# A transformer layer on one core: the weights' stage moved into attention's prologue, the batch change moved into two rounds

## The chip, the cores and the metric

The kernel runs on one core of one Trainium2 chip. The metric is the device time of one execution in microseconds (us). The kernel before takes 3903.04 us, the median of 3 runs (3902.7 to 3904.28).

TensorE (PE in the profile) multiplies and transposes; its weight loads are PEld. VectorE is DVE, ScalarE is ACT, GpSimd is POOL. SyncE (SP) issues the DMAs. Each engine takes its instructions strictly in the order of its own program and waits on semaphores that the others raise.

## The reference

One layer with B = 4 batches of S = 1024 tokens, D = 512, and H = 16 heads (here: 8 pairs of heads):

```python
x = x + attention(layernorm(x))           # the part that this change touches
x = x + expert_ffn(layernorm(x))          # router, 32 experts with 4 chosen, a shared expert

# attention(x):
q = rmsnorm((x @ wq) per head, q_norm_w);      latent = x @ w_kv_down
k = rmsnorm(rope(latent @ w_k_rope | latent @ w_k_nope), k_norm_w);   q = rope(q)
p = softmax(causal(q k^T / sqrt(128)))
out = (p @ (latent @ wv)) @ wo
```

All is float32. A product runs as three passes over a number split in two parts (`mm3`): "hi" is a copy rounded to float32r, made by ACT, and "lo" is the rest, original minus hi, made by DVE or POOL.

## The kernel before

Five stages follow one another, each with its own block of engine programs: `prepare_weights`, `attention`, and the three of the expert part (`ffn_tokens`, `dispatch`, `experts`). The change touches the first two; in the third it only merges four semaphores into one, with the same order of work.

**`prepare_weights` (lines 57 to 141).** For each of the 8 pairs of heads SP loads 2560 columns of weights (1280 for query and key, "wqk"; 256 for `wv`, 1024 for `wo`). ACT makes hi of all (L102), DVE lo (L111), TensorE multiplies `wv` with `wo` (six 512-column passes), ACT and DVE split the product (L104, L114), and POOL stores hi and lo of wqk and of the product in DRAM.

**`attention` (lines 262 to 845).** It works in rounds: one round is one pair of heads of one batch, so there are 32. A round has 16 steps (8 tiles of 128 rows, 2 heads). Each step writes scores of one tile and head, takes the maximum and the exponential, transposes the probabilities, and at written-out steps multiplies them with the latent ("values") and with the product of `wv` and `wo` ("out", "late_out"). The same round projects queries and keys for the next round ("project" 0 to 7 at steps 1 to 12, then POOL's norm and rope, then "turn_qk" at steps 4 to 15). What each step contains, and its order on each engine, is written out by hand in `attention_bodies` (L186): every entry is a kind of work and a number, and each engine's `step` function walks the list. Rounds 2 to 7 of a batch are one hardware loop over the body `regular`; the first and last are unrolled.

- Before a batch, its 1024 rows must be layer-normed and transposed: "stats" (DVE, and POOL's reciprocal root, L495 and L498), "normal" (POOL, L504: `x_in` to `xn`), "turn_x" (four transposes, L783, then ACT's hi at L540 and DVE's lo at L629), "lat" (the latent, 12 passes of 512 columns) and "turn_lat". In the `prologue` this is done for batch 0; for the other three it is done inside the last round of the batch before (`batch_end`), which therefore projects later than other rounds do (`late_project_at`, `late_turn_qk_at`).
- The weights of a round come from the first stage's DRAM copies, hi and lo apart (`load_wqk`, L415, issued when "project" 7 of the round is filled; `load_wvo`, L420).
- The eight-bank PSUM is cut into two scores slots, two "turn" banks for transposes and two "misc" banks for products. Each pair is used in turn: a transpose waits until the use two before it has been read by ACT and DVE.

Of the kernel before, what the change touches and what calls it, by code (L numbers as in the profile page):

```python
# [34 lines left out]
WO = 2 * D  # L35

# [20 lines left out]
def prepare_weights(nc, attn_w, w_hi_dram, w_lo_dram):  # L57


    WIDE = WQK + WV + WO  # L60
    with ExitStack() as ctx:
        def sb(name, shape, dt):
            return ctx.enter_context(nc.sbuf_tensor(name, shape, dt))

        def sem(name):
            return ctx.enter_context(nc.semaphore(name))

        raw = sb("pw_raw", [P, 2, WIDE], F32)
        hi = sb("pw_hi", [P, 2, WIDE], F32R)
        lo = sb("pw_lo", [P, 2, WIDE], F32R)  # L70
        vo_hi = sb("pw_vo_hi", [P, 2, 2, D], F32R)
        vo_lo = sb("pw_vo_lo", [P, 2, 2, D], F32R)
        vo_ps = ctx.enter_context(nc.psum_tensor("pw_vo_ps", [P, 2, 2, BANK], F32))
        loaded = [sem("pw_loaded0"), sem("pw_loaded1")]
        hi_done, lo_done = sem("pw_hi_done"), [sem("pw_lo_done0"), sem("pw_lo_done1")]
        vo_filled, vo_hi_done, vo_lo_done = sem("pw_vo_filled"), sem("pw_vo_hi_done"), sem("pw_vo_lo_done")
        stored = [sem("pw_stored0"), sem("pw_stored1")]
        STORES = 4 * 16

        def wv_of(x, s, h):  # L80
            return x[:, s, WQK + h * DL:WQK + (h + 1) * DL]

        def wo_of(x, s, h):
            return x[:, s, WQK + WV + h * D:WQK + WV + (h + 1) * D]

        block = ctx.enter_context(nc.Block())

        @block.sync
        def _(sp):
            with sp.Fori(0, PAIRS // 2) as g:  # L90
                for s in range(2):
                    sp.wait_ge(lo_done[s], g)
                    sp.dma_start(raw[:, s, :], attn_w[bass.ds(2 * g + s, 1)].rearrange("o p n -> (o p) n")) \
                      .then_inc(loaded[s], 16)

        @block.scalar
        def _(act):
            with act.Fori(0, PAIRS // 2) as g:
                for s in range(2):
                    act.wait_ge(loaded[s], 16 * g + 16)  # L100
                    act.wait_ge(stored[s], STORES * g)
                    nc.scalar.activation(hi[:, s, :], raw[:, s, :], ACT.Copy).then_inc(hi_done, 1)  # L102
                    act.wait_ge(vo_filled, 2 * g + s + 1)
                    nc.scalar.activation(vo_hi[:, s], vo_ps[:, s], ACT.Copy).then_inc(vo_hi_done, 1)  # L104

        @block.vector
        def _(dve):
            with dve.Fori(0, PAIRS // 2) as g:
                for s in range(2):
                    dve.wait_ge(hi_done, 2 * g + s + 1)  # L110
                    nc.vector.tensor_tensor(lo[:, s, :], raw[:, s, :], hi[:, s, :], ALU.subtract) \  # L111
                      .then_inc(lo_done[s], 1)
                    dve.wait_ge(vo_hi_done, 2 * g + s + 1)
                    nc.vector.tensor_tensor(vo_lo[:, s], vo_ps[:, s], vo_hi[:, s], ALU.subtract) \  # L114
                      .then_inc(vo_lo_done, 1)

        @block.tensor
        def _(pe):
            with pe.Fori(0, PAIRS // 2) as g:
                for s in range(2):  # L120
                    pe.wait_ge(lo_done[s], g + 1)
                    pe.wait_ge(vo_lo_done, 2 * g)
                    for h in range(2):
                        mm3(nc.tensor, vo_ps[:, s, h, :], (wv_of(hi, s, h), wv_of(lo, s, h)),
                            (wo_of(hi, s, h), wo_of(lo, s, h)), signal=vo_filled if h == 1 else None)

        @block.gpsimd
        def _(pool):
            with pool.Fori(0, PAIRS // 2) as g:
                for s in range(2):  # L130
                    pool.wait_ge(lo_done[s], g + 1)
                    for src, dst in ((hi, w_hi_dram), (lo, w_lo_dram)):
                        pool.dma_start(dst[bass.ds(2 * g + s, 1), :, 0:WQK].rearrange("o p n -> (o p) n"),
                                       src[:, s, 0:WQK].bitcast(F32)).then_inc(stored[s], 16)
                    pool.wait_ge(vo_lo_done, 2 * g + s + 1)
                    for src, dst in ((vo_hi, w_hi_dram), (vo_lo, w_lo_dram)):
                        pool.dma_start(dst[bass.ds(2 * g + s, 1), :, WQK:WQK + WO].rearrange("o p n -> (o p) n"),
                                       src[:, s].rearrange("p h n -> p (h n)").bitcast(F32)) \
                            .then_inc(stored[s], 16)
            for s in range(2):  # L140
                pool.wait_ge(stored[s], STORES * (PAIRS // 2))


class Body:


    def __init__(self, steps):
        self.steps = steps
        self.misc, self.turns = {}, {}
        for step in steps:  # L150
            for what, n, back in step:
# [7 lines left out]
                if what in ("turn_x", "last_turn_x"):  # L159
                    self.turns["turn_x", n] = len(self.turns)  # L160
# [22 lines left out]
X_STAGES = 3  # L183


def attention_bodies():  # L186
# [22 lines left out]
    def body(after, heads, fresh, split):  # L209
        steps = []  # L210
        for u in range(STEPS):
            step = []
            if fresh:
                step += [("stats", k, 0) for k in stats_at.get(u, [])]
                step += [("normal", k, 0) for k in stats_at.get(u - 1, [])]
                step += [("turn_x", k, 0) for k in turn_x_at.get(u, [])]
            if heads:
                step += [("turn_qk", i, 0) for i in (late_turn_qk_at if fresh else turn_qk_at).get(u, [])]
# [5 lines left out]
            if fresh:  # L224
                step += [("turn_lat", n, 0) for n in turn_lat_at.get(u, [])]
                step += [("last_turn_x", k, 0) for k in last_turn_x_at.get(u, [])]
                step += [("lat", n, 0) for n in lat_at.get(u, [])]
            step += [("late_" + what, t, back) for what, t, back in outs(u, after, late_outs_at)]
            if heads:
                step += [("project", i, 0) for i in (late_project_at if fresh else project_at).get(u, [])]  # L230
# [11 lines left out]
    for k in range(TB):  # L242
        step = [("stats", k + 2, 0)] if k + 2 < TB else []
        step += [("normal", k + 1, 0)] if k + 1 < TB else []
        first_steps.append(step + [("turn_x", k, 0)])
# [1555 lines left out]
```

## Time and profile before

| | us |
|---|---|
| median of 3 runs | 3903.04 |
| the profiled execution, its own time | 3907.04 |
| its span, first to last instruction | 3905.3 |
| weights' stage | 0 to 99 |
| attention: prologue | 99 to 203 |
| attention: 32 rounds | 203 to about 2545 |
| expert part | from there to the end |

Over the whole span TensorE's matmuls are busy 87%, DVE 57%, POOL 50%, ACT 44%. These shares mix stages. A busy time of matmuls counts pipelined instructions, so a stretch with 97% is one without gaps. TensorE runs at one of two clock levels, 1.2 or 2.4 GHz; the column "PEclk" is the granted clock as a share of 2.4 GHz, averaged over a stretch. In a table by stretch the engines stand in the order PE, PEld, DVE, ACT, POOL, each with its busy time and its count of instructions, then PEclk, the DMA engines' mean share and GB/s.

### The profile page before, as it was taken

Reading aid. Unit: us, or ns where it says so; the run is one execution under the profiler, and the core shown is the slowest. Engines: PE = TensorE matmul, PEld = TensorE weight load, DVE = VectorE, ACT = ScalarE, POOL = GpSimd, SP = SyncE. Lnnn points to the kernel's source line nnn. Section 1 sums busy time; section 2 is a strip of 40 time slices with the busy share of each in tenths; the row PEclk is TensorE's granted clock in tenths of the full one; section 3 lists DMA queues with packets and bytes.
Section 4 is the critical chain, followed back from the end, with each engine's and each line's share of the span. In section 5 each row is a group of like instructions: output and inputs, shape, how many; then the busy total and the mean of one; then the engine's idle time right before and its main releaser. Section 6 shows DMA issues by size and latency. Waiting matters only on the chain. (4 is left out here: it accounts for less than half of the span.)

```text
span 3905.3 us, 67370 instructions
## 1 busy us (share of the span) xinstructions
PE 3414.8 (87%) x19108; PEld 2780.3 (71%) x19109; DVE 2212.6 (57%) x3914; ACT 1714.9 (44%) x5019; POOL 1950.4 (50%) x3171
## 2 busy tenths in 40 slices
PE   2389999799999799999799999959994999999997
PEld 1378888678888688888678888737773777667775
DVE  3266666566676567667567667655553443334343
ACT  3255555355555355555355555423331333333332
POOL 1544445344544454444354454224334777777773
PEclk8699999899999899999899999979997999999999
DMA  7200101021100120011111010022213666666664
GB/s 301 84 16 36 38 35 46 30 76 36 38 33 26 51 76 29 31 38 35 46 68 39 35 38 35 35 103 86 65 54 99 148 158 160 160 159 155 158 130 65
DMA packets 97047, 297.85 MB, mean 76 GB/s; under 512 B 14561, under 2 KB 15074, under 8 KB 91554
## 3 DMA queue, kind: packets, MB, share of 16 engines
q1 hardware_dynamic: 52290, 193.28, 14.1%
q0 software_dynamic: 44640, 103.18, 12.3%
q8 instruction: 52, 0.85, 0.1%
q14 instruction: 65, 0.53, 0.0%
HBM read 208.99 MB, written 87.43 MB: 76 GB/s over the span
## 5 line engine op out<-in xcount | busy, mean ns | idle before, releaser
L540 ACT ACTIVATE at_pT_hi<-at_turn 128x384 fp32r<-128x384 f32 (+3 forms) x768 | 356.2, 491 | 692.9 <-PE at_turn L805 692.5
L629 DVE TENSOR_TENSOR at_pT_lo<-at_turn,at_pT_hi 128x384 fp32r<-128x384 f32 (+3 forms) x768 | 402.5, 551 | 362.4 <-ACT at_pT_hi L540 361.7
L511 POOL TENSOR_TENSOR at_sums_eps<-at_sums,at_att_eps 128x4 f32<-128x4 f32 x256 | 51.6, 201 | 996.6 <-ACT at_squares L620 996.6
L670 DVE TENSOR_REDUCE at_minus_max<-at_slot 128x1 f32<-128x512 f32 (+7 forms) x512 | 383.9, 750 | 262.6 <-PE at_slot L842 262.6
L573 ACT ACTIVATE at_probs<-at_slot,at_minus_max 128x512 f32<-128x512 f32 (+7 forms) x512 | 382.4, 747 | 111.2 <-DVE at_minus_max L670 107.2
L692 DVE SCALAR_TENSOR_TENSOR at_acc<-at_misc,at_row_inv,at_acc 128x512 f32<-128x512 f32 x512 | 382.7, 748 | 41.6 <-PE at_misc L45 12.7
L805 PE MATMUL at_turn<-at_ident,at_probs 128*128 128x128 f32 x2304 | 359.1, 282 | 16.5 <-DVE at_pT_lo L629 7.3
L620 ACT ACTIVATE at_squares<-at_misc 128x128 f32<-128x128 f32 x1024 | 268.3, 278 | 133.0 <-PE at_misc L45 132.5
L43 PE MATMUL at_misc<-at_wqk_hi,at_xT_hi 128*128 128x256 f32 x1024 | 312.2, 305 | 4.1 <-DVE at_latT_lo L629 2.1
L43 PE MATMUL at_misc<-at_wvo_hi,at_oT_hi 128*128 128x512 f32 x512 | 247.8, 484 | 70.4 <-DVE at_qk L674 39.2
L805 PEld LDWEIGHTS at_turn<-at_ident,at_probs 128*128 128x128 f32 x2304 | 271.4, 144 | 51.1 <-DVE at_pT_lo L629 14.4
L525 POOL TENSOR_TENSOR at_turned<-at_qk,at_rope 128x64 f32<-128x64 f32 x1024 | 297.4, 322 | 20.0
L45 PE MATMUL at_misc<-at_wqk_hi,at_xT_lo 128*128 128x256 f32 x1024 | 291.4, 285 | 0.0
L44 PE MATMUL at_misc<-at_wqk_lo,at_xT_hi 128*128 128x256 f32 x1024 | 291.1, 284 | 0.0
L518 POOL TENSOR_TENSOR at_qk<-at_qk,at_rstd 128x512 f32<-128x512 f32 x256 | 266.4, 1040 | 37.9 <-DVE at_qk L674 1.8
L1548 POOL DMA_INDIRECT out<-ex_y,ex_token x160 | 255.3, 1596 | 53.2 <-issue 44.0
L43 PE MATMUL at_slot<-at_qkT_hi 128*128 128x512 f32 (+3 forms) x768 | 272.8, 355 | 6.1 <-ACT at_probs L573 4.6
L43 PE MATMUL ex_gate_up<-ex_w_hi,ex_rowsT_hi 128*128 x640 | 268.5, 420 | 8.2 <-DVE ex_rowsT_lo L1627 2.5
L514 POOL TENSOR_TENSOR at_rstd<-at_sums_eps,at_minus_half 128x4 f32<-128x4 f32 x256 | 260.6, 1018 | 20.0
L44 PE MATMUL at_slot<-at_qkT_lo,at_qkT_hi 128*128 128x512 f32 (+3 forms) x768 | 267.9, 349 | 0.0
L45 PE MATMUL at_slot<-at_qkT_hi,at_qkT_lo 128*128 128x512 f32 (+3 forms) x768 | 266.2, 347 | 0.0
L43 PE MATMUL at_misc<-at_pT_hi,at_lat_hi 128*128 128x512 f32 (+1 forms) x640 | 250.4, 391 | 2.7 <-DVE at_pT_lo L629 2.7
(269 smaller groups left out, 9168.4 us busy)
## 6 DMA issues: line engine op xcount, KB each, us to landing
ex_w_raw<-in_w SPq DMA_DIRECT2D x32, 1536.0 KB, 7.4
at_wqk_hi<-scratch_w_hi SPq DMA_DIRECT2D x33, 640.0 KB, 3.8
at_wqk_lo<-scratch_w_lo SPq DMA_DIRECT2D x33, 640.0 KB, 5.0
at_wvo_hi<-scratch_w_hi SPq DMA_DIRECT2D x32, 512.0 KB, 3.6
at_wvo_lo<-scratch_w_lo SPq DMA_DIRECT2D x32, 512.0 KB, 4.4
pw_raw<-in_attn_w SPq DMA_DIRECT2D x8, 1280.0 KB, 8.4
at_x_in<-in_x SPq DMA_DIRECT2D x32, 256.0 KB, 2.6
at_acc<-in_x SPq DMA_DIRECT2D x16, 512.0 KB, 4.8
```

The source lines that it names most:

```text
L43: pe.matmul(out, a, b, start=start, stop=False)
L44: pe.matmul(out, a, b_rest, start=False, stop=False)
L45: last = pe.matmul(out, a_rest, b, start=False, stop=stop)
L518: nc.gpsimd.tensor_tensor(tile, tile, rstd[:, n, :].unsqueeze(2).to_broadcast([P, 4, DK]), ALU.mult).then_inc(qk_scaled, 1)
L525: nc.gpsimd.tensor_tensor(turned[:, o, 2 * kind:2 * kind + 2], both[:, 2 * kind:2 * kind + 2], rope[:, o, t, kind].unsqueeze(1).to_broadca ...
L540: nc.scalar.activation(dst, src, ACT.Copy).then_inc(signal, 1)
L573: nc.scalar.activation(probs[:, buffer, at:at + width], slot[:, u % 2, 0:width], ACT.Exp, bias=minus_max[:, u % 2:u % 2 + 1], accum_out=ro ...
L620: last = nc.scalar.activation(squares[:, k, :], bank("project", i)[:, k * DK:(k + 1) * DK], ACT.Square, accum_out=sums[:, i, k:k + 1])
L629: nc.vector.tensor_tensor(dst, src, high, ALU.subtract).then_inc(signal, 1)
L670: nc.vector.tensor_reduce(minus_max[:, one], slot[:, u % 2, 0:width], AXIS_X, ALU.max, negate=True).then_inc(max_ready, 1)
L692: nc.vector.scalar_tensor_tensor(out=acc[:, t, :], in0=bank("out", t, h), scalar=row_inv[:, column:column + 1], in1=acc[:, t, :], op0=ALU. ...
L805: last = nc.tensor.transpose(into[:, k - blocks[0], :], probs[:, buffer, at + k * P:at + (k + 1) * P], ident[:])
```

## The change

- The stage `prepare_weights` is gone. Query and key weights are no longer split once and stored: each round loads its 1280 raw columns (640 KB instead of twice 640 KB), and hi and lo are made in that round by ACT and POOL, at step 13 ("split_w"). SP issues the next raw load after that.
- The products of `wv` and `wo` for the 8 pairs are made in attention's prologue ("vo" and "vo_out" at steps 3 to 13), in tiles that are idle there; SP stores them.
- The layer norm is one ACT instruction per tile, in place in `x_in` (scale and shift per row; POOL computes the shift, `ln_shift`). `xn` is gone. In the prologue it reads the rows from `acc`, which holds x anyway.
- A batch change is spread over the last two rounds of a batch: a new unrolled body `before_end` and `batch_end`. Both project at the regular steps; the loop is one round shorter. `x_in` has 4 stages instead of 3.
- Constants (norm weights, rope tables) are made at step 2 of the prologue instead of ahead of it.

```diff
-        prepare_weights(nc, attn_w, w_hi_dram, w_lo_dram)
-        attention(nc, x, w_kv_down, q_norm_rows, k_norm_rows, cos, sin, w_hi_dram, w_lo_dram,
+        attention(nc, x, attn_w, w_kv_down, q_norm_rows, k_norm_rows, cos, sin, vo_hi_dram, vo_lo_dram,
...
-    stats_at = {0: [0, 1], 1: [2], 2: [3], 3: [4], 4: [5], 5: [6], 6: [7]}
-    turn_x_at = {2: [0], 3: [2], 4: [3], 5: [4], 6: [5], 7: [6], 8: [7]}
-    last_turn_x_at = {2: [1]}
-    lat_at, turn_lat_at = {5: [1], 9: [0]}, {6: [1], 10: [0]}
-    late_project_at = {7: [0], 8: [1], 9: [2], 10: [3], 11: [4], 12: [5, 6], 13: [7]}
-    late_turn_qk_at = {10: [0], 11: [1], 12: [2], 13: [3], 14: [4, 5], 15: [6, 7]}
+    split_w_at = 13
+    coming_first = {
+        "stats": {1: [0], 3: [1], 5: [2], 7: [3], 9: [4], 11: [5], 14: [6]},
+        "rstd": {2: [0], 4: [1], 6: [2], 8: [3], 10: [4], 12: [5], 15: [6]},
+        "normal": {3: [0], 5: [1], 7: [2], 9: [3], 11: [4], 14: [5]},
+        "turn_x": {5: [0], 7: [1], 9: [2], 11: [3]}, "lat": {12: [1]}, "turn_lat": {}}
+    coming_last = {
+        "stats": {0: [7]}, "rstd": {1: [7]}, "normal": {0: [6], 2: [7]},
+        "turn_x": {1: [4], 2: [5], 3: [6], 5: [7]}, "lat": {6: [0]}, "turn_lat": {0: [1], 7: [0]}}
...
+    first_at = {
+        "stats": {0: [0, 1], 1: [2, 3], 2: [4, 5], 3: [6, 7]}, "rstd": {0: [0, 1], 1: [2, 3], 2: [4, 5], 3: [6, 7]},
+        "normal": {k: [k] for k in range(TB)}, "turn_x": {k + 1: [k] for k in range(TB)},
+        "turn_qk": {9 + i: [i] for i in range(TB)}, "turn_lat": {6: [1], 10: [0]}, "lat": {5: [1], 9: [0]},
+        "project": {5: [0], 6: [1], 7: [2], 8: [3], 10: [4], 11: [5], 12: [6], 13: [7]},
+        "first_w": {0: [0]}, "split_w": {14: [0]}, "consts": {2: [0]},
+        "vo": {3: [0], 4: [1], 7: [2], 8: [3], 9: [4], 10: [5], 11: [6], 12: [7]},
+        "vo_out": {4: [0], 5: [1], 8: [2], 9: [3], 10: [4], 11: [5], 12: [6], 13: [7]}, "scores": {17: [0]}}
```

On SP:

```diff
+                    if what == "split_w":
+                        sp.wait_ge(wqk_lo_done, r + 3)
+                        load_wqk((r + 3) % PAIRS if static else sp.snap((r + 3) % PAIRS))
```

On POOL:

```diff
+            def split_wqk(j):
+                pool.wait_ge(wqk_hi_done, j + 1)
+                nc.gpsimd.tensor_tensor(wqk_lo[:], wqk_raw[:], wqk_hi[:], ALU.subtract).then_inc(wqk_lo_done, 1)
...
-                        nc.gpsimd.tensor_scalar(xn[:, n % 2, :], x_in[:, n % X_STAGES, :], mean_var[:, n, 0:1],
-                                                ln_rstd[:, n:n + 1], ALU.subtract, ALU.mult).then_inc(xn_ready, 1)
+                        nc.gpsimd.tensor_scalar(ln_shift[:, one], mean_var[:, n, 0:1], ln_rstd[:, one], -1.0,
+                                                ALU.mult, ALU.mult).then_inc(ln_shift_ready, 1)
```

On ACT (at the end of a step come "project", "split_w", "vo" and "vo_out", in this order):

```diff
+                    nc.scalar.activation(x_in[:, k % X_STAGES, :], row, ACT.Identity, bias=ln_shift[:, k:k + 1],
+                                         scale=ln_rstd[:, k:k + 1]).then_inc(xn_ready, 1)
...
+                for n, _ in of("split_w"):
+                    act.wait_ge(misc_filled, misc0 + (body.misc["project", TB - 1] + 1))
+                    split_wqk(r + 2)
+                for j, _ in of("vo"):
+                    act.wait_ge(vo_loaded[j % 2], 16 * (j // 2) + 16)
...
+                    high(vw_hi[j % 2], vo_raw[j % 2], vw_hi_done)
+                for j, _ in of("vo_out"):
+                    act.wait_ge(vo_filled, j + 1)
```

On TensorE:

```diff
-                            pe.wait_ge(wqk_loaded, 32 * (r + 2))
+                            pe.wait_ge(wqk_lo_done, r + 2)
...
+                    if what == "vo":
+                        v = n % 2
+                        pe.wait_ge(vw_lo_done, n + 1)
...
+                        for h in range(2):
+                            mm3(nc.tensor, slot[:, v, h * D:(h + 1) * D],
...
```

In the prologue DVE makes lo of the raw `wv` and `wo` ("vo", 1280 columns, `vw_lo`) and of the product ("vo_out", 1024 columns), both at the end of its step.

## Rows read from the trace of the kernel before

**Rows 1.** Busy time by stretch: stretch, length, engines' busy us (instructions), PEclk, DMA.
```profile
0.00:99.40 99.40, 23.40 (x48) 14.58 (x49) 32.41 (x16) 31.58 (x21) 17.41 (x36) 0.86 0.78 295
99.40:152.64 53.24, 8.54 (x32) 5.77 (x33) 13.86 (x37) 4.81 (x8) 23.94 (x33) 0.50 0.38 133
99.40:190.94 91.54, 37.77 (x204) 31.84 (x204) 26.00 (x56) 18.02 (x74) 47.26 (x85) 0.65 0.22 78
466.31:535.05 68.74, 66.39 (x423) 55.81 (x422) 47.38 (x80) 38.35 (x133) 32.09 (x73) 1.00 0.10 34
672.58:791.69 119.11, 93.43 (x501) 77.08 (x499) 65.58 (x115) 45.01 (x146) 55.46 (x97) 0.86 0.12 44
1272.60:1389.55 116.95, 91.59 (x501) 75.50 (x499) 65.54 (x115) 45.14 (x146) 55.47 (x97) 0.88 0.13 44
1870.21:1989.04 118.83, 92.89 (x501) 76.48 (x499) 65.65 (x115) 45.11 (x146) 55.68 (x98) 0.87 0.13 44
```

**Rows 2.** Waits, 672.58 to 791.69: waiter, releaser, total us, times, longest.
```profile
PE at_turn L783 <- POOL at_xn L504: 17.6, 5, 4.1
...
PE at_turn L805 <- DVE at_xT_lo L629: 2.3, 3, 1.0
```

**Rows 3.** Timeline, 0 to 205 us: start, duration, engine, line, operation [idle before].
```profile
6.78 1.28 ACT L102 ACT_TABLE_LOAD   x1 [6.63 <-DMA pw_raw<-in_attn_w]
...
118.19 1.11 PE L783 MATMUL at_turn<-at_ident,at_xn 128*128 128x128 f32 x4 [5.21 <-POOL at_xn L504]
...
152.64 0.78 PE L43 MATMUL at_misc<-at_xT_hi,at_down_hi 128*128 128x512 f32 x1
...
157.93 0.60 ACT L540 ACTIVATE at_latT_hi<-at_misc 128x512 fp32r<-128x512 f32 x1 [4.31 <-PE at_misc L45]
...
202.90 0.79 PE L43 MATMUL at_slot<-at_qkT_hi 128*128 128x512 f32 x1 [1.41 <-DVE at_qkT_lo L629]
```

**Rows 4.** Groups by line and shape, whole run: count, busy us, mean ns, idle before.
```profile
L102 ACT ACTIVATE pw_hi<-pw_raw 128x2560 fp32r<-128x2560 f32 x8 | 18.7, 2332 | 4.3 <-DMA scratch_w_lo<-pw_vo_lo 4.3
...
L104 ACT ACTIVATE pw_vo_hi<-pw_vo_ps 128x1024 fp32r<-128x1024 f32 x8 | 8.2, 1023 | 47.3 <-PE pw_vo_ps L45 47.3
...
L620 ACT ACTIVATE at_squares<-at_misc 128x128 f32<-128x128 f32 x1024 | 268.3, 278 | 133.0 <-PE at_misc L45 132.5
...
L540 ACT ACTIVATE at_xT_hi<-at_turn 128x512 fp32r<-128x512 f32 x32 | 19.1, 597 | 123.7 <-PE at_turn L783 123.5
...
L111 DVE TENSOR_TENSOR pw_lo<-pw_raw,pw_hi 128x2560 fp32r<-128x2560 f32 x8 | 22.6, 2826 | 26.0 <-ACT pw_hi L102 26.0
...
L114 DVE TENSOR_TENSOR pw_vo_lo<-pw_vo_ps,pw_vo_hi 128x1024 fp32r<-128x1024 f32 x8 | 9.8, 1225 | 32.9 <-ACT pw_vo_hi L104 32.9
...
L629 DVE TENSOR_TENSOR at_xT_lo<-at_turn,at_xT_hi 128x512 fp32r<-128x512 f32 x32 | 22.1, 690 | 88.0 <-ACT at_xT_hi L540 87.8
...
L1557 POOL TENSOR_TENSOR ex_w_lo<-ex_w_raw,ex_w_hi x31 | 210.8, 6801 | 11.2 <-ACT ex_w_hi L1607 10.7
```

**Rows 5.** Instructions in order of time, TensorE, regular round from 466.31 us.
```profile
466.35 0.61 PE L777 MATMUL at_turn<-at_ident,at_qk 128*128 128x128 f32 x4
466.71 0.48 PE L43 MATMUL at_misc<-at_wvo_hi,at_oT_hi 128*128 128x512 f32 x1
...
483.06 0.36 PE L43 MATMUL at_misc<-at_wqk_hi,at_xT_hi 128*128 128x256 f32 x1
...
484.93 0.39 PE L43 MATMUL at_slot<-at_qkT_hi 128*128 128x512 f32 x1
```

**Rows 6.** Instructions in order of time, ACT and POOL, the same regular round.
```profile
472.04 0.60 ACT L540 ACTIVATE at_qkT_hi<-at_turn 128x512 fp32r<-128x512 f32 x1 [2.10 <-PE at_turn L777]
...
470.32 0.20 POOL L511 TENSOR_TENSOR at_sums_eps<-at_sums,at_att_eps 128x4 f32<-128x4 f32 x1
...
474.41 0.32 POOL L532 TENSOR_TENSOR at_qk<-at_turned 128x64 f32<-128x64 f32 x1
486.79 0.20 POOL L511 TENSOR_TENSOR at_sums_eps<-at_sums,at_att_eps 128x4 f32<-128x4 f32 x1 [12.07 <-ACT at_squares L620]
```

More of the change, by code:

```diff
@@ L54, in wait_apart @@
     eng.tensor_tensor(scratch[:, column:column + 1], scratch[:, 0:1], scratch[:, 0:1], ALU.add)
[L57 to L141, printed above, removed]
@@ L207, in outs, with body, of_coming @@
         return [("out", t, 0) for t in at.get(u, [])] + [("out", t, 1) for t in at.get(u + STEPS, []) if after]
-    def body(after, heads, fresh, split):
+    def body(after, heads, coming, split):
+        def of_coming(what, u):
+            return [(what, n, 0) for n in coming[what].get(u, [])] if coming else []
         steps = []
         for u in range(STEPS):
[L212 to L216, printed above, removed]
+            step = of_coming("stats", u) + of_coming("rstd", u) + of_coming("normal", u) + of_coming("turn_x", u)
             if heads:
-                step += [("turn_qk", i, 0) for i in (late_turn_qk_at if fresh else turn_qk_at).get(u, [])]
+                step += [("turn_qk", i, 0) for i in turn_qk_at.get(u, [])]
             step += values(u, after) + outs(u, after, outs_at)
@@ L223, in body @@
                 step.append(("probs", u - 2 + STEPS, 1))
[L224 to L227, printed above, removed]
+            step += of_coming("turn_lat", u) + of_coming("lat", u)
             step += [("late_" + what, t, back) for what, t, back in outs(u, after, late_outs_at)]
             if heads:
-                step += [("project", i, 0) for i in (late_project_at if fresh else project_at).get(u, [])]
+                step += [("project", i, 0) for i in project_at.get(u, [])]
+                if u == split_w_at:
+                    step.append(("split_w", 0, 0))
             if split and u == 3:
@@ L239, in body @@
         return Body(steps)
-    first_steps = [[("stats", 0, 0), ("stats", 1, 0), ("normal", 0, 0)]]
[L242 to L245, printed above, removed]
-    first_steps.append([("lat", 1, 0), ("project", 0, 0)])
-    first_steps.append([("turn_lat", 1, 0), ("lat", 0, 0), ("project", 1, 0)])
-    first_steps.append([("turn_lat", 0, 0), ("project", 2, 0)])
-    for i in range(TB):
-        first_steps.append([("turn_qk", i, 0)] + ([("project", i + 3, 0)] if i + 3 < TB else []))
-    first_steps.append([("scores", 0, -1)])
+    first_at = {
[6 more added lines that the diff above has]
+        "vo_out": {4: [0], 5: [1], 8: [2], 9: [3], 10: [4], 11: [5], 12: [6], 13: [7]}, "scores": {17: [0]}}
+    first_steps = [[(what, n, -1 if what == "scores" else 0) for what, at in first_at.items() for n in at.get(k, [])]
+                   for k in range(18)]
     tail_steps = []
@@ L602, in step @@
                     high(oT_hi[:, n % 2, :], bank("values", n), oT_hi_done)
+                for k, _ in of("normal"):
+                    act.wait_ge(ln_shift_ready, b * TB + k + 1)
+                    if body is prologue and k >= X_STAGES:
+                        act.wait_ge(turn_filled, turn0 + (body.turns["turn_x", k - X_STAGES] + 1))
+                    row = acc[:, tile_in(k), :] if body is prologue else x_in[:, k % X_STAGES, :]
+                    nc.scalar.activation(x_in[:, k % X_STAGES, :], row, ACT.Identity, bias=ln_shift[:, k:k + 1],
+                                         scale=ln_rstd[:, k:k + 1]).then_inc(xn_ready, 1)
                 for n, _ in of("turn_lat"):
```

281 lines of the change are left out of this document (172 added, 109 removed).

## The prediction, made before the change was run

> **What bounds the kernel now.** I read the busy time by stretch first, because the shares over the whole span mix stages. A regular round takes 68.74 us, and TensorE's matmuls cover 66.39 of them [rows 1]: there the matrix work sets the time, and the other engines have room (DVE 47.4, ACT 38.4, POOL 32.1). Two places are different. Until 202.9, when the first scores are written [rows 3], TensorE is busy 23.4 of the first 99.4 us and 37.8 of the next 91.5 [rows 1]: there a chain from engine to engine sets the time. And the last round of a batch takes 119.1, 117.0 and 118.8 us instead of 68.7 [rows 1]. The waits of the first of them say why: TensorE stands 17.6 us before the transposes of rows that POOL normalises [rows 2], and the granted clock falls to 0.86, so that its matmuls cover 93.4 us where a round's own work is 66.4. The three excesses are 50.4, 48.2 and 50.1, in sum 148.7 us. The change goes at exactly these places. It leaves the expert part alone (merged semaphores keep the order of work; nothing).
>
> **The prologue.** The weights' stage and the old prologue, 202.9 us, become one walk of 18 steps. I follow its chain with the durations of rows 3 to 6; "slow" and "fast" are TensorE at 1.2 and at 2.4 GHz.
>
> Unit prices. ACT: 512 columns 0.6, 1024 columns 1.0, 1280 columns 2.33 / 2 = 1.2, the four squares of a projection 4 x 0.28 = 1.1. DVE: 512 columns 0.7, 1024 columns 1.2, 1280 columns 2.83 / 2 = 1.4 [rows 4]. TensorE slow: four transposes 1.1, "lat" 157.93 - 152.64 = 5.3, so 0.44 per 512 columns [rows 3], hence 3.3 for the 15 half-width passes of a projection and 2.65 for the six of a "vo". Fast: four transposes 0.36, a projection 484.93 - 483.06 = 1.87 [rows 5], "vo" 6 x 2 x 0.125 = 1.5. POOL's work on one projection: from 470.32 to 474.73, 4.4 [rows 6].
>
> Steps 0 to 6. The first weights are there at 6.8, the table load ends at 8.1 [rows 3]; the new first load is 512 + 640 KB against 1280, so I keep that time. ACT's copy of the first round's weights ends at 9.3, "normal" 0 at 9.9. Then a tile takes transposes 1.1 + copy 0.6 + next "normal" 0.6 + hand-overs 0.15 = 2.45: tile 2 is normalised near 14.8. Now DVE is late: before its first "vo" it has eight statistics, the constants and three lo's, which is the 13.9 us of the old turn phase [rows 1] less four lo's, 11.1; begun near 5 and held some 5 us for the first two tiles, it is free at about 21.5. Then in order: DVE 1.4, TensorE "vo" 0 2.65, "turn_x" 3 behind it 1.1 (27), ACT 0.6 + 0.6 + 1.2, DVE 1.4, "vo" 1 and "turn_x" 4 3.9 (35), "lat" 5.3 (40.3), ACT 0.6 and DVE 1.4 (42.3), project 0 3.3, transposes 2.2, project 1 2.5: about 50.
>
> Steps 7 to 12. Each is a closed chain: project, squares 1.1, copy of the raw "vo" 1.2 (it stands behind the squares in ACT's step), DVE's lo 1.4, "vo" on TensorE, the next step's transposes, hand-overs 0.4. Fast it is 1.87 + 1.1 + 1.2 + 1.4 + 1.5 + 0.36 + 0.4 = 7.8, slow 3.3 + 1.1 + 1.2 + 1.4 + 2.65 + 1.1 + 0.4 = 11.2; with the "lat" of step 9 and one "turn_lat" six of them take 48 or 70 us. POOL's 4.4 per projection fits inside either. TensorE is busy 48% of such a step when fast and 63% when slow. Rows 1 show a clock of 0.65 at 41% busy and 0.86 at 78%, so I take the middle, 58: step 12 ends at 108.
>
> Steps 13 to 17. Transposes and project 7 3, squares 1.1, POOL 4.4, transposes and the two copies 2.2: first scores at about 119 (100 to 133 by the two clocks). The stores of the last product land at about the same time, and only the first exponential waits for them. **Gain 202.9 - 119 = 84**, between 70 and 103.
>
> By the Trainium skill ("TensorE: Matmul & The Clock Gate", section "HAM oscillation — how this bites in real kernels") short bursts of matmuls between waits fall back to the lower clock each time; this speaks against the new steps. By that rule they run slow throughout; the trace agrees in part, as the 0.65 at 41% busy shows a mixture.
>
> **The batch change.** What must remain is TensorE's own extra work: 40 transposes at 0.36 / 4 and 24 passes of 0.25, 3.6 + 6.0 = 9.6 us. Added to it are stalls. A "turn_x" takes one of the two turn banks, and the second half of the next probabilities needs it back: ACT 0.6 and DVE 0.7 after DVE's row maximum, against 0.8 of other transposes. Three waits of this kind cost 2.3 us before [rows 2], at the slower clock; at full clock I put 1.1 each. At steps 5, 7 and 9 of `before_end` and 3 and 5 of `batch_end` nothing else stands between: 5.5. The rest (step 2, the latent's evacuation, a crowded DVE in steps 0 to 3, where it is nearly as long as TensorE) I put at 2.5. So 17.6 per change, from 9.6 with no stall to 26 with twice as many. "normal" moves from POOL to ACT, 0.6 instead of POOL's wait; eight of them per change in ACT's free 30 us of a round. DVE's statistics move earlier by a round and hide in its free 21 us. SP's row loads now wait behind single "turn_x" steps, several steps ahead of need. POOL's chain per tile goes into its idle time, the one in step 12 stands ahead of project 7 but TensorE is then 2.8 us later itself, by "lat". **Gain 148.7 - 3 x 17.6 = 96**, between 71 and 120.
>
> No row shows ACT's Identity with a scale and shift per row. The nearest are the copy of the same shape, 0.6 [rows 4], and a table load in front of it, 1.28 [rows 3]. I take the copy; with loads before and after, a "normal" would take 3.2 and come at a step of 3 to 7 us, mostly exposed where stalls already stand.
>
> **The split in each round** (31 of them). ACT's 1.2 stands at the end of step 13, ahead of the copy at 472.04, before which ACT waits 2.10 us for TensorE [rows 6]: covered, with 0.9 over. POOL's subtraction is 1280 / 3072 of 6.80, 2.8 us [rows 4]; it comes after project 7, ends at 474.7 and has 12.07 us of idle time behind it [rows 6]; it would end at 477.6, and TensorE first needs it at 483.06 [rows 5]. SP waits for it and then loads the next round's weights, a round ahead of need; the store of outputs behind it in `batch_end` is not due before. So nothing. If ACT's cover is gone it costs 31 x 1.2 = 37; no gain below nothing, since the halved weight traffic (DMA share 0.10 [rows 1]) waits for nobody.
>
> **Sum.** The profiled execution took 3907.0 us, its span 3905.3, and 1.7 lie around it. 3907.0 - 84 - 96 = 3727. The median is 4.0 us below this execution: **3723 us**.
>
> **Rivals.**
> *The prologue runs slow throughout.* Steps 7 to 12 take 70 instead of 58: 3735. For it: 24% busy in the first stage, whose passes take the slow pace; against it: the steps are twice as dense.
> *The split shows.* ACT's copy delays steps 14 and 15, where tiles are short and every hand-over counts: + 37, 3760. For it: a margin of only 0.9; against it: the idle time is the same in every round.
> *The batch change keeps a wait for rows.* ACT reaches "normal" late, because in its order it stands behind exponentials and the probabilities' copies, and TensorE waits as it did for POOL, 17.6 us a change: + 53, 3776. Against it: "normal" is placed two steps or more before its transposes.
> *The change doesn't do what it says:* spread over two rounds, the row chain still costs its 50 us in new stalls; only the prologue gains: 3823 - 4 = 3819.
> *Slower.* One mechanism: POOL's subtraction of the weights ends after TensorE's project 0 at step 1. It decides from 483.06 - 474.73 = 8.3 us on, and to lose 180 us it must exceed that by 5.8 in 31 rounds. At 16 us it would cost 31 x 7.7 = 239: 3962. Against it: the same form of instruction takes 6.80 for 2.4 times the columns [rows 4].
>
> **How the numbers follow.** Forecast 0.62, slow prologue 0.12, split shows 0.10, wait for rows 0.11, not as it says 0.03, slower 0.02 (with less than 0.01 of it within 0.2%, about what a measurement can tell from no change). The range takes in the first four cases: at the low end prologue and batch change each near its better bound, 3690 (3723 - 16 - 17), at the high end the fourth case, 3778. Faster 0.98, same 0.005, slower 0.015.
>
> **What would show it.** Right: first scores near 119; in steps 7 to 12 of the prologue DVE's lo of "vo" ends TensorE's wait; last two rounds of a batch together near 155 us with TensorE's clock at 1.0; regular rounds of 68.7 with POOL's 2.8 us subtraction in its gap. Wrong: regular rounds over 69; waits of TensorE for "normal"; table loads on ACT in `before_end`; "vo" waiting for its raw load.

## The result and the profile after

The changed kernel takes 3729.18 us, the median of 4 runs (3725.7 to 3732.79), against 3902.87 before (here the median of 4 runs): a ratio of 0.9554, 95% interval 0.9538 to 0.9571. The forecast was 3723, range 3690 to 3778. The profiled execution took 3729.7 us, its span 3727.7; before it was 3907.0 and 3905.3.

By stretch (stretch, length, busy us of PE, PEld, DVE, ACT, POOL with instructions, PEclk, DMA share, GB/s), in the changed kernel: the prologue to the first scores, its steps with products of weights, a regular round, and `before_end`, `batch_end` and the round after them. The marks of rounds are those of [rows 1], the issue of the query and key weights.

```profile
0.00:116.47 116.47, 59.52 (x264) 48.97 (x266) 48.66 (x76) 46.62 (x113) 49.97 (x111) 0.85 0.43 154
58.00:108.00 50.00, 31.82 (x134) 26.85 (x134) 20.54 (x22) 18.87 (x50) 16.05 (x36) 0.73 0.41 145
456.64:525.31 68.67, 66.31 (x422) 55.81 (x420) 47.31 (x81) 39.51 (x133) 34.99 (x73) 1.00 0.07 25
525.31:600.41 75.10, 69.86 (x444) 58.62 (x442) 54.00 (x94) 43.96 (x141) 40.81 (x91) 1.00 0.15 51
600.41:683.46 83.05, 73.42 (x462) 61.65 (x463) 55.33 (x97) 45.91 (x147) 37.00 (x79) 1.00 0.10 34
683.46:753.33 69.87, 66.11 (x422) 55.86 (x421) 48.52 (x82) 40.25 (x134) 34.98 (x73) 1.00 0.21 71
```

The regular round is what it was [rows 1]. The batch change has 22.0 us above three regular rounds (75.10 + 83.05 + 69.87 - 3 x 68.67), at a clock of 1.00, where one round before had some 50 above a regular round, at a clock of 0.86 to 0.88. What TensorE waits for in those three rounds (waiter, releaser, total us, times, longest), and under the dots the same for a regular round:

```profile
PE at_turn L799 <- DVE at_xT_lo L607: 6.7, 6, 1.5
PE at_misc L44 <- DVE at_qk L654: 4.7, 9, 1.8
PE at_misc L44 <- DVE at_oT_lo L607: 2.7, 3, 0.9
PE at_turn L799 <- DVE at_lat_raw L697: 1.6, 1, 1.6
PE at_turn L791 <- DVE at_pT_lo L607: 1.6, 1, 1.6
PE at_turn L799 <- DVE at_pT_lo L607: 0.7, 2, 0.3
PE at_misc L44 <- DVE at_acc L672: 0.5, 1, 0.5
...
PE at_misc L44 <- DVE at_qk L654: 1.2, 3, 0.5
PE at_misc L44 <- DVE at_oT_lo L607: 0.9, 1, 0.9
PE at_turn L799 <- DVE at_pT_lo L607: 0.2, 1, 0.2
```

No wait for normalised rows is left (17.6 us in [rows 2]). The prologue, in order of time on all engines: the closed chain of one of its steps (product, project, squares, copy of the raw weights, DVE's lo, next product; the tiles `at_probs`, `at_pT` and `at_slot` are lent to it), then the first scores, and two issues of output weights that mark the end of the first round and the last round.

```profile
90.48 0.79 PE L44 MATMUL at_slot<-at_pT_hi 128*128 128x512 f32 x1 [3.92 <-DVE at_pT_lo L607]
...
93.92 0.56 PE L44 MATMUL at_misc<-at_wqk_hi,at_xT_hi 128*128 128x256 f32 x1
...
96.70 0.28 ACT L582 ACTIVATE at_squares<-at_misc 128x128 f32<-128x128 f32 x1 [1.81 <-PE at_misc L46]
...
97.72 1.28 ACT L490 ACTIVATE at_pT_hi<-at_probs 128x1280 fp32r<-128x1280 f32 x1
...
99.03 1.49 DVE L607 TENSOR_TENSOR at_pT_lo<-at_probs,at_pT_hi 128x1280 fp32r<-128x1280 f32 x1 [3.41 <-ACT at_pT_hi L490]
...
100.58 0.79 PE L44 MATMUL at_slot<-at_pT_hi 128*128 128x512 f32 x1 [3.92 <-DVE at_pT_lo L607]
...
116.47 0.76 PE L44 MATMUL at_slot<-at_qkT_hi 128*128 128x512 f32 x1 [1.50 <-DVE at_qkT_lo L607]
...
203.08 0.35 SPq L334 DMA_DIRECT2D at_wvo_hi<-scratch_vo_hi  x1
...
2328.33 0.34 SPq L334 DMA_DIRECT2D at_wvo_hi<-scratch_vo_hi  x1
```

The last two marks stand at 292.48 and 2498.98 in the trace before. With them the span of 177.6 us that was gained divides so:

| stretch | forecast | measured | how |
|---|---|---|---|
| prologue to first scores | 84 | 86.4 | 202.90 [rows 3] - 116.47 |
| first round | 0 | 3.0 | 292.48 - 202.90 less 203.08 - 116.47 |
| three batch changes | 96 | 81.1 | 148.7 of the prediction - (22.0 + 22.0 + 23.6) |
| all other rounds, the split in them | 0 | 0.2 | the rest up to the last mark, 170.65 |
| expert part | 0 | 6.9 | 3905.3 - 2498.98 less 3727.7 - 2328.33 |

The sum came within 3 us (180 against 177.6), and part of that is luck, two errors that cancel: 15 us too much for the batch change, 12 us of gains that were not forecast. The median lies 6 us above the forecast of 3723; the rest of that is the term of 4.0, since the execution profiled before stood 4.2 us above its median and the one after only 0.5.

### The profile page after: what moved, and what is told of

Its sections match the earlier page's. It is cut to its first block and busy times, and to the rows that moved or that the text cites. A ratio compares the mean times of both kernels' runs of the same rounds, so it can differ in the third digit from the quotient of the medians.

```text
span 3727.7 us, 66579 instructions
## 1 busy us (share of the span) xinstructions
PE 3368.5 (90%) x19108; PEld 2748.6 (74%) x19109; DVE 2198.0 (59%) x3914; ACT 1759.1 (47%) x5081; POOL 1972.3 (53%) x3172
## 3 DMA queue, kind: packets, MB, share of 16 engines
q8 instruction: 62, 1.02, 0.1%
## 5 line engine op out<-in xcount | busy, mean ns | idle before, releaser
L799 PE MATMUL at_turn<-at_ident,at_probs 128*128 128x128 f32 x2304 | 350.0, 276 | 34.9 <-DVE at_xT_lo L607 20.0
L799 PEld LDWEIGHTS at_turn<-at_ident,at_probs 128*128 128x128 f32 x2304 | 263.3, 141 | 69.6 <-DVE at_xT_lo L607 24.3
L46 PE MATMUL ex_gate_up<-ex_w_hi,ex_rowsT_lo 128*128 x640 | 252.4, 394 | 0.0
```

Of the source, the lines that this page charges most:

```text
L46: last = pe.matmul(out, a_rest, b, start=False, stop=stop)
L799: last = nc.tensor.transpose(into[:, k - blocks[0], :], probs[:, buffer, at + k * P:at + (k + 1) * P], ident[:])
```

## The experiments

Each kernel was compared with runs of the kernel before on the same chip (medians 3905.8 to 3907.3).

**The changed kernel again.** Unaltered.

> The changed kernel itself once more, unaltered. In its first profiled execution the part behind attention (from the last load of output weights, 2328.33, to the end, 3727.7) took 1399.4 us against 1406.3 before, a gain of 7 us that no step of the change explains; in the other kernels run here, all with the same work there, it took 1402 to 1412. Theory (the 7 us are variation from one execution to the next): 1402 to 1410 in this one, so 3730 to 3740 in all, with marks in attention equal to those of the first to 1 us. Rival (the merged semaphores shorten that part): 1398 to 1401, 3727 to 3730.

3734.88 us, ratio 0.9555 (0.9542 to 0.9568). First scores at 117.21, the last issue of output weights at 2327.28 against 2328.33, and from there to the end of the span (3733.8) 1406.5 us against 1406.3 before. So the 6.9 us of the expert part are variation from one execution to the next; the kernels below, whose expert part does the same work, took 1402 to 1412 there. Attention alone gained 171 to 172. The first scores vary too: in eight executions here whose prologues are the same, but for a copy or a subtraction repeated near the end in three, they came at 115.7 to 121.3.

**The order in the prologue's steps.**

The first loop below stands first in ACT's step, ahead of "first_w"; the second on DVE ahead of "turn_x" and "turn_qk"; the loops in the old places keep products 0 and 1.

```diff
+                for j, _ in [v for v in of("vo") if v[0] >= 2]:
+                    act.wait_ge(vo_loaded[j % 2], 16 * (j // 2) + 16)
+                    if j >= 2:
+                        act.wait_ge(vo_filled, j - 1)
+                    high(vw_hi[j % 2], vo_raw[j % 2], vw_hi_done)
...
+                for j, _ in [v for v in of("vo") if v[0] >= 2]:
+                    dve.wait_ge(vw_hi_done, j + 1)
+                    low(vw_lo[j % 2], vo_raw[j % 2], vw_hi[j % 2], vw_lo_done)
```

> The changed kernel with one reordering: in the prologue's steps 7 to 12 ACT's copy of a raw output product's weights and DVE's lo of them stand first in the step instead of behind the projection's squares. Theory (closed chain): a step of 10.1 us (90.48 to 100.58) shrinks to TensorE's own work, 2.7 + 1.1 + 2.7 = 6.5 us at the pace seen there, TensorE's wait of 3.9 before each product goes to under 1, first scores at 116.5 - 6 x 3.6 = 95, the time at 3729 - 22 = 3707. Rival 1 (the raw loads or the stores set the step): the wait stays near 3.9 but ends on a DMA, time within 4 of 3729. Rival 2 (POOL's chain on each projection sets it): steps of about 8, first scores near 104, 3717.

3710.78 us, ratio 0.9496 (0.9483 to 0.9509); first scores at 88.44, 28 us earlier (21 expected). What TensorE waits for from 45 us to the first scores, in this kernel:

```profile
PE at_turn L776 <- POOL at_qk L482: 8.8, 3, 3.7
PE at_slot L44 <- DVE at_pT_lo L612: 2.6, 3, 1.5
...
```

and in the changed one:

```profile
PE at_slot L44 <- DVE at_pT_lo L607: 23.0, 6, 3.9
PE at_turn L768 <- POOL at_qk L482: 6.1, 1, 6.1
...
```

The chain was what set the step. Its waits before the products fell from 23.0 us to 2.6, the granted clock between 50 and 70 us is 1.00 (0.83 before), the products follow one another by 3.9 to 5.4 us from 57.48 on, and POOL is next: busy 9.3 of 10 us. The two rivals fall as first causes; the second is what bounds the step now. About 2 us came back in the first round (177.32 - 88.44 = 88.9 instead of 86.6).

**The clock alone.**

```diff
+                            for _ in range(24):
+                                nc.tensor.matmul(slot[:, v, 0:P], ident_b[:], mask_b[:], start=True, stop=True)
                         pe.wait_ge(vw_lo_done, n + 1)
```

> The changed kernel with 24 idle matmuls of 128 columns (identity by mask, into the bank that the product then overwrites) on TensorE in front of each output product from the third on, where TensorE waits 3.9 us for DVE's lo. Nothing else is moved, so the closed chain of prologue steps 7 to 12 stays. Theory of the prediction (a step is 7.8 us at 2.4 GHz and 11.2 at 1.2; the 10.1 seen are a mixture): the product goes from 2.7 to 1.5 us, the projection from 2.7 to 1.9, the transposes from 0.7 to 0.4; the step falls to 7.8, first scores at 116.5 - 6 x 2.3 = 103, the time at 3729 - 14 = 3715. Rival (the clock isn't raised by such matmuls, or the step doesn't hang on it): steps of 10.1 or longer, time 3729 or more. Against e1_vo_early it also tells which is the larger: the order (18 us there) or the clock.

24 idle matmuls keep TensorE at work while it waits for DVE's lo. 3730.85 us, ratio 0.9551 (0.9538 to 0.9564): no change in the time, where 14 us were expected. TensorE, in order of time, three products in a row:

```profile
81.19 0.50 PE L44 MATMUL at_slot<-at_pT_hi 128*128 128x512 f32 x1 [2.56 <-DVE at_pT_lo L607]
...
84.91 1.51 PE L829 MATMUL at_slot<-at_mask_b,at_ident_b 128*128 128x128 bf16 x24
88.98 0.50 PE L44 MATMUL at_slot<-at_pT_hi 128*128 128x512 f32 x1 [2.56 <-DVE at_pT_lo L607]
...
98.34 0.50 PE L44 MATMUL at_slot<-at_pT_hi 128*128 128x512 f32 x1 [2.56 <-DVE at_pT_lo L607]
...
111.89 0.76 PE L44 MATMUL at_slot<-at_qkT_hi 128*128 128x512 f32 x1 [1.50 <-DVE at_qkT_lo L607]
```

In one of its five steps the clock stayed up (granted 1.00), and that step took 88.98 - 81.19 = 7.79 us, the prediction's fast figure; in the next it fell on the way (0.82) and the step took 9.36. The first scores came 4.6 us earlier than in the changed kernel, and the first round gave 2.7 of them back (201.21 - 111.89 = 89.3). Of the 10.1 us the clock alone is 2.3; the order, with the clock that came with it, gave 5 in e1_vo_early.

**POOL beside DVE.** e1_vo_early, with DVE's lo of the raw weights reading one operand from a bank, so that these products lack their low part:

```diff
-                    low(vw_lo[j % 2], vo_raw[j % 2], vw_hi[j % 2], vw_lo_done)
+                    low(vw_lo[j % 2], vo_raw[j % 2], slot[:, j % 2, 0:1].to_broadcast([P, WVO]), vw_lo_done)
```

> e1_vo_early with DVE's lo of the raw product weights, from the third product on, taking its second operand from one column of a TensorE bank instead of the rounded weights in SBUF, so that the products lack their low part; width, place and signals stay. In e1_vo_early three of POOL's operations that start during such a lo take 2.38 instead of 1.04, 2.14 instead of 1.02 and 1.52 instead of 0.20 us, and end just as the lo ends. Theory (an operation of DVE with both inputs in SBUF keeps POOL from its own reads until it ends): with one input from the bank POOL's operations take 1.04, 1.02 and 0.20, TensorE's 8.8 us of waits for POOL in this stretch fall to about 5, first scores at 85 instead of 88.4. Rival (POOL is slowed by the transfers, whose share is 0.76 to 0.88 there): POOL's operations stay as long, first scores at 88.4.

First scores at 86.78 (88.44), 3706.31 us, ratio 0.9487 (0.9473 to 0.9502). POOL and DVE in order of time, first in e1_vo_early:

```profile
55.94 2.38 POOL L468 TENSOR_TENSOR at_qk<-at_qk,at_rstd 128x512 f32<-128x512 f32 x1
55.94 1.48 DVE L612 TENSOR_TENSOR at_pT_lo<-at_probs,at_pT_hi 128x1280 fp32r<-128x1280 f32 x1
...
65.67 1.48 DVE L612 TENSOR_TENSOR at_pT_lo<-at_probs,at_pT_hi 128x1280 fp32r<-128x1280 f32 x1
65.70 1.52 POOL L461 TENSOR_TENSOR at_sums_eps<-at_sums,at_att_eps 128x4 f32<-128x4 f32 x1
```

and with one input from the bank:

```profile
52.54 1.49 DVE L612 TENSOR_TENSOR at_pT_lo<-at_probs,at_slot 128x1280 fp32r<-128x1280 f32 x1 [0.47 <-ACT at_pT_hi L490]
52.88 0.20 POOL L461 TENSOR_TENSOR at_sums_eps<-at_sums,at_att_eps 128x4 f32<-128x4 f32 x1
...
57.53 1.02 POOL L464 TENSOR_TENSOR at_rstd<-at_sums_eps,at_minus_half 128x4 f32<-128x4 f32 x1
57.65 1.48 DVE L612 TENSOR_TENSOR at_pT_lo<-at_probs,at_slot 128x1280 fp32r<-128x1280 f32 x1
58.69 1.04 POOL L468 TENSOR_TENSOR at_qk<-at_qk,at_rstd 128x512 f32<-128x512 f32 x1
```

With both inputs in SBUF, POOL's operation ends one length of its own after DVE's (55.94 + 1.48 + 1.04 = 58.46, it ended at 58.32); with one it takes its usual 1.04 beside it. TensorE's waits for POOL fell from 8.8 to 6.3 us. The transfers, which stayed (DMA share 0.71 and 0.70 from 45 us to the first scores), are not the cause. The edit also takes one column for all 1280; that this is not the cause either shows in e1_vo_early itself, where DVE reads 1024 full columns from a bank and POOL beside it takes its usual 1.02 and 1.04:

```profile
67.29 1.02 POOL L464 TENSOR_TENSOR at_rstd<-at_sums_eps,at_minus_half 128x4 f32<-128x4 f32 x1
67.82 1.23 DVE L612 TENSOR_TENSOR at_oT_lo<-at_slot,at_oT_hi 128x1024 fp32r<-128x1024 f32 x1
68.45 1.04 POOL L468 TENSOR_TENSOR at_qk<-at_qk,at_rstd 128x512 f32<-128x512 f32 x1
```

The first scores gained 1.7 us of the 3.4 expected, and that is close to what executions differ (best2 below, with e1_vo_early's prologue, has 87.83); POOL's lengths are the finding.

**Which part of the batch change did it.** POOL normalises again, in the two-round schedule:

```diff
-                for k, _ in of("normal"):
+                for k, _ in of("normal") if body is prologue else []:
...
+                        nc.gpsimd.tensor_scalar(x_in[:, n % X_STAGES, :], x_in[:, n % X_STAGES, :], mean_var[:, n, 0:1],
+                                                ln_rstd[:, n:n + 1], ALU.subtract, ALU.mult).then_inc(xn_ready, 1)
```

> The changed kernel with the rows of a coming batch normalised by POOL (in place, 2.08 us each) instead of by ACT; the prologue keeps ACT. Theory (the spread over two rounds is what took the wait for rows away, because every row has two steps or more ahead of its transposes): the excess per change stays at 22 to 24, time 3729 to 3735. Rival (ACT's 0.8 us per row is what took it away): TensorE waits for rows as before, 17.6 us a change and a lower clock with it, 3729 + 53 = 3782 or more.

3734.38 us, ratio 0.9560 (0.9547 to 0.9573), the same as the changed kernel. And ACT's normalisation alone, in the one round of the kernel before:

```diff
-                    if what == "normal":
+                    if what == "normal" and body is prologue:
...
+                    nc.scalar.activation(xn[:, k % 2, :], x_in[:, k % X_STAGES, :], ACT.Identity,
+                                         bias=ln_shift[:, k:k + 1], scale=ln_rstd[:, k:k + 1]).then_inc(xn_ready, 1)
```

> The kernel before with one part of the change: in the last round of a batch ACT normalises the rows (Identity with a scale and a shift per row, into the same two buffers) instead of POOL; the batch change stays in one round. Theory (the spread is what matters; in one round the rows still pass DVE's statistics, POOL's two or three small operations and ACT in a chain two steps long): gain at most 15, time 3888 to 3903. Rival (the 17.6 us wait was POOL's 2.08 us operation): the wait goes and the clock stays up, 3903 - 53 = 3850 or less.

3852.50 us, ratio 0.9857 (0.9842 to 0.9872): 54 us gained, as the rival said. TensorE's waits for rows in the first batch change of this kernel, where [rows 2] have 17.6:

```profile
PE at_turn L795 <- ACT at_xn L613: 3.3, 2, 2.1
```

Over four rounds, and above 68.7 for each, the first change costs 50.7 us before, 28.0 with ACT alone, 23.3 with the spread alone and 22.2 with both (before 893.44 - 567.78, and so on, less 4 x 68.67 or 4 x 68.74). The two parts cure the same wait, so their gains don't add: either alone takes most of it away, the spread nearly all, and beside the spread ACT's part is worth nothing that could be measured.

**The turn banks.** "turn_x" behind the step's project:

```diff
-            step = of_coming("stats", u) + of_coming("rstd", u) + of_coming("normal", u) + of_coming("turn_x", u)
+            step = of_coming("stats", u) + of_coming("rstd", u) + of_coming("normal", u)
...
+            step += of_coming("turn_x", u)
```

> The changed kernel with each 'turn_x' of the batch changes moved behind the step's project (ahead of the scores) on TensorE, ACT and DVE, instead of to the front of the step. Theory (the bank that a turn_x takes is needed back by the second half of the probabilities, so the two rounds lose 3.6 + 3.1 us to waits on DVE's lo of xT): those waits go to under 1, each change's excess falls from 22 to 15, the time from 3729 to 3709. Rival 1 (the same bank is needed back wherever turn_x stands): the wait moves to the turn_x or to the next probabilities, excess stays at 21 to 23, time within 4 of 3729. Rival 2: the scores come later by ACT's copies behind the squares, excess 25 or more, 3738.

3744.41 us, ratio 0.9585 (0.9572 to 0.9598): slower. In order of time on TensorE, step 2 of `batch_end`, which has no project between probabilities and "turn_x":

```profile
617.65 0.66 PE L806 MATMUL at_turn<-at_ident,at_probs 128*128 128x128 f32 x4 [1.52 <-DVE at_xT_lo L611]
621.08 1.08 PE L781 MATMUL at_turn<-at_ident,at_x_in 128*128 128x128 f32 x4 [2.77 <-DVE at_pT_lo L611]
```

In `before_end` the stalls of 1.1 to 1.4 us were gone, but the "out" of step 8 waited 1.76 instead of 0.24 us for DVE. The two waits above, 4.3 us close together, are new in their place, and from there the matmuls run longer. From 547.58 to 634.90 all of TensorE's waits sum to 10.5 us, against 9.6 in the same stretch of the changed kernel, but the granted clock fell to 0.94 (1.00) and PE busy rose from 73.4 to 76.7: the clock made most of the loss. DVE's lo ahead of its row maximum instead:

```diff
+                if body is not prologue:
+                    turned_x("turn_x")
                 for u, _ in of("softmax"):
```

> The changed kernel with DVE's lo of a turned tile of the coming batch put ahead of its row maximum in the step, instead of behind it. Theory (the turn bank comes back late because DVE's row maximum of up to 1.2 us stands ahead of the lo): in the second to last round the five waits on DVE's lo of xT fall from 5.5 us to about 2.5, the excess per change from 22 to 19, time 3720. Rival (DVE then waits for ACT's copy, and the row maximum, the exponential and the probabilities come later by that): new waits of TensorE for ACT's exponentials or for the scores' bank, excess the same or up to 6 more, time 3729 to 3747.

3736.71 us, ratio 0.9562 (0.9549 to 0.9575): no gain. The waits on xT fell from 6.7 to 5.5 us over the two rounds, the longest from 1.5 to 1.1, and a new one of 1.5 stands at a "turn_x"; the stretch between marks that was 83.1 us became 84.2 to 85.7. And a mixture, on e1_vo_early's order:

```diff
+LATE_X = (0, 2, 4, 5, 6, 7)
+            step += [t for t in of_coming("turn_x", u) if t[1] not in LATE_X]
...
+            step += [t for t in of_coming("turn_x", u) if t[1] in LATE_X]
```

> e1_vo_early's order in the prologue, and of the eight 'turn_x' of a batch change those of batch_end and the first and third of before_end moved behind the step's project, the second and fourth of before_end left in front (in e3_turnx_late batch_end gained 1.3 us a change, and the steps of the second and fourth of before_end lost). Theory (each moved turn_x of before_end loses its stall of 1.1 to 1.2 us and gives it to nothing else, since the step after it has neither outputs nor the latent): 3 x (1.3 + 2 x 1.15) = 11 us under e1_vo_early, 3700. Rival (as in e3_turnx_late the copies behind the squares delay DVE's next work): only batch_end's 4 us, 3707, or none, 3711.

3709.13 us, ratio 0.9498 (0.9485 to 0.9511): no better than e1_vo_early. My choice of tiles rested on a misreading: the marks cut a round at step 4 of the next body, so what I had put down to `before_end` was steps 1 and 2 of `batch_end`. The stalls behind tiles 0, 2 and 7 did go, 1.1 us each, but the waits around tiles 4 to 6 grew, and attention's rounds came out within 1 us of e1_vo_early's. Tiles 4 to 6 in front and 0, 2 and 7 behind was not run.

**The split.** POOL's subtraction three and four times in a round:

```diff
+                for i in range(times - 1):
+                    nc.gpsimd.tensor_tensor(wqk_lo[:], wqk_raw[:], wqk_hi[:], ALU.subtract).then_inc(again, 1)
+                    pool.wait_ge(again, (j - 1) * (times - 1) + i + 1)
```

> The changed kernel with POOL's subtraction of the round's weights done three times, one after the other, in each of the 31 rounds (first round's excepted): 2 x 3.0 us more. The first of them ended 5.35 us before TensorE's project 0 needed it (387.76 against 393.11). Theory (POOL's slack hides it up to that point, and what exceeds it shows in full): 6.0 - 5.35 = 0.7 a round, regular rounds 69.4, time 3729 + 22 = 3751. Rival 1 (no slack, since POOL's chain of the next projection or SP's load behind it is late next): 31 x 6 = 186, 3915. Rival 2 (TensorE makes it up from waits later in the round): rounds of 68.7, 3729.

> The changed kernel with POOL's subtraction of the round's weights done four times in each of the 31 rounds: 3 x 3.0 us more. Theory (deciding point at 5.35 us beyond one subtraction): 9.0 - 5.35 = 3.7 a round, regular rounds 72.4, time 3729 + 115 = 3844; with three times it is 3751. Rival 1 (no slack): 31 x 9 = 279, 4008. Rival 2 (made up later in the round): under 3790.

Three times: 3764.74 us, ratio 0.9635 (0.9621 to 0.9650). Four times: 3917.86, ratio 1.0028 (1.0017 to 1.0039), a little slower than before the change. With four, a regular round (the one from 984.99 us): TensorE's longest wait,

```profile
PE at_misc L44 <- POOL at_wqk_lo L437: 3.6, 1, 3.6
```

and the busy times:

```profile
984.99:1060.04 75.05, 69.13 (x421) 58.18 (x421) 47.37 (x81) 39.69 (x133) 43.73 (x76) 0.95 0.07 23
```

The wait is 3.6 us, as the deciding point at 5.35 us of slack says, but the round is 6.4 longer: the granted clock falls to 0.95, and the same matmuls are busy 69.13 instead of 66.3. With three, the wait is 0.6 at a clock of 1.00 and a round is 69.5, as expected. But attention is 37 us longer (2365.33 - 2328.33) instead of 22: 5 of it up to the first round's end, and 3 x 4 in the round where a batch change begins, which takes 72.8 to 73.3. DVE's wait in the first of them,

```profile
DVE at_stats L710 <- DMA at_x_in<-in_x: 4.2, 1, 4.2
```

and SP's issues in order of time:

```profile
540.13 0.33 SPq L330 DMA_DIRECT2D at_wqk_raw<-in_attn_w  x1
540.67 1.76 SPq L327 DMA_DIRECT2D at_x_in<-in_x  x4
```

SP waits for POOL's subtraction before the next weights' load, and the coming batch's rows stand behind that in its queue: the load of weights is issued 53.6 us behind the round's mark (486.53), where the changed kernel has 47.6 (525.31 - 477.74). ACT's copy twice, in the same manner:

> The changed kernel with ACT's copy of the round's weights (1.26 us at the end of step 13) done twice in each of the 31 rounds. In the changed kernel ACT still waits 0.94 us for TensorE before the copy that follows. Theory (the copy is covered by that wait; what exceeds it shows in full): 1.3 - 0.94 = 0.35 a round, 3729 + 11 = 3740, regular rounds 69.0. Rival 1 (no cover; steps 14 and 15 are short): 31 x 1.3 = 40, 3769. Rival 2 (TensorE has other work between, so the lateness of one copy doesn't reach it): 68.67 a round, 3729.

3740.02 us, ratio 0.9574 (0.9561 to 0.9587), whose interval overlaps the changed kernel's (0.9542 to 0.9568). The total looks like the theory's 3740, but regular rounds stay at 68.70, ACT's wait before "turn_qk" copies falls from 1.5 to 0.6 us a round, and nothing reaches TensorE. In the profiled execution the first scores come late (121.26), and the copy isn't why: the last product already stands at 105.29 (100.58 in the changed kernel), ahead of the first doubled copy at 115.39, with a granted clock of 0.74 from 20 to 110 us (0.83), and from the product to the scores it is 16.0 against 15.9 us. What the transposes in between wait for is POOL:

```profile
105.29 0.79 PE L44 MATMUL at_slot<-at_pT_hi 128*128 128x512 f32 x1 [3.92 <-DVE at_pT_lo L611]
...
118.64 1.11 PE L772 MATMUL at_turn<-at_ident,at_qk 128*128 128x128 f32 x4 [6.16 <-POOL at_qk L483]
```

So rival 2 holds, and the agreement with the theory's total is chance.

## Why the prediction was right, and where it wasn't

**The prologue** (84, measured 86.4). The closed chain was there, link by link, and e1_vo_early shows that it set the time. The forecast of a mixture of both clocks held: 10.1 us in the step shown, between 7.8 and 11.2, and e2_warm gave 7.79 for the fast one. Its parts were off in both directions: steps 0 to 6 ended at 43 instead of 50, since the table load doesn't stand behind the first weights any more (it is at 0.83, the first copy at 6.34) and the first "lat" ran mostly at the upper clock; steps 7 to 12 took 60 instead of 58, the tail 13 instead of 11. That they came out so near 84 is partly luck. The rival of a prologue that is slow throughout fits only in part: the granted clock was 0.67 to 0.83 in the stretches of 10 us from 50 us on, not 0.5. The rule beside it, of the Trainium skill ("TensorE: Matmul & The Clock Gate", section "HAM oscillation — how this bites in real kernels"), says that each burst behind a long wait starts at the lower clock; the trace agrees for four of the six products (a first pass of 0.79 or 0.80 us) and not for the two that start at 0.50.

**The batch change** (17.6 left per change, measured 22.0 to 23.6). The mechanism held, the term was 4.4 us too small (6 in the third change). In the first change TensorE's own work is 10.5 (9.6 forecast): PE busy in the three rounds less three regular ones, 69.86 + 73.42 + 66.11 - 3 x 66.31. The stalls on the turn bank are 6.7 over six waits, 1.1 each as forecast (5.5 for five). What was mis-sized most is "the rest", put at 2.5: two waits at the latent's transposes are 3.2, and the remaining waits are 1.7 over those of regular rounds, 4.9 in all. Three ways to move the bank's stalls were tried and none gained. That the bank itself is the limit is argued from this and not shown: no kernel with a third bank for transposes was run. "normal" takes 0.81 us on ACT, not the 0.6 I took, and is hidden; no table load stands near it.

The change's own credit went to the wrong half: I argued from ACT's 0.6 instead of POOL's wait, and e5_pool_normal shows that the schedule alone does it.

**The split** (0, measured 0.2 or less). Both covers are real. POOL's slack is 387.76 to 393.11, 5.35 us (5.5 forecast), and ACT's cover is larger than the gap of 0.9 that I trusted. In the rival "slower" the place and the point were right, the price wasn't: it counted lateness one to one, and e6_pool_x4 lost 183 us (3917.86 - 3734.88), and so fell behind the kernel before, with 3.6 us of lateness a round where I asked for 5.8.

**The rivals** of the batch change and of the split don't show: no wait for rows, regular rounds of 68.67, and a spread that costs 22 us and not 50.

**What I left out.** 3 us in the first round. From the first scores to the end of that round, before and in the changed kernel:

```profile
202.90:292.48 89.58, 84.71 (x514) 71.21 (x515) 58.33 (x94) 50.28 (x166) 40.17 (x90) 0.95 0.04 16
116.47:203.08 86.61, 81.72 (x514) 68.81 (x515) 58.29 (x94) 51.34 (x167) 43.20 (x92) 0.98 0.07 24
```

The same 514 matmuls are busy 3.0 us less, and that is all of it: the granted clock of the first three stretches of 10 us was 0.71, 0.97 and 0.86 before, 0.85, 1.00 and 1.00 after. The first rounds of e1_vo_early and e2_warm (88.9 and 89.3 us) differ from the changed kernel's in the same way, with matmuls busy 84.0 and 84.4. Why the clock rises sooner in some kernels isn't shown. The expert part's 6.9 are variation.

## What to carry to other kernels

Where the forecast is a sum, give every leftover a row of its own: "the rest, 2.5" was the one term of the batch change without one, and it missed by most (4.9). When two parts of a change cure the same wait, their gains don't add, so test each alone before giving credit. Price a new wait on TensorE with the clock that may fall behind it, and follow a moved wait into the queue of the engine that issues DMAs.

## What the runs showed of the hardware

A wait of 3.6 us per round cost 6.4, because TensorE's granted clock fell to 0.95 over the round: 2.8 us came from the same matmuls running longer (e6_pool_x4). Before the change the same shows in `batch_end`: 17.6 us of waits and some 17 us of longer matmuls (93.4 busy, less 66.4 of a regular round and 10.5 of the batch change's own work) [rows 1, 2].

POOL's operations that read SBUF stood still while DVE ran a subtraction with both inputs in SBUF: 0.20 became 1.52 us and 1.04 became 2.38 (e1_vo_early). By the Trainium skill ("SBUF — State Buffer", section "Who interferes with whom") DVE takes its second SBUF input over a read port that it shares with POOL, as an exclusive lock. The traces agree: with one input from PSUM POOL's operations kept their 0.20, 1.02 and 1.04 beside it (e8_one_input).
